# Head B's exponential on VectorE for ten of 64 score tiles of a chunk

**Profiler page.** One profiled execution on the slowest core, in us unless ns is written; L12 is line 12 of the kernel. 1 busy time (PEld: TensorE's weight loads), 2 busy tenths in 40 slices (PEclk: granted clock), 3 DMA queues, 4 the chain that ended last, 5 costly groups with the idle time before them and its releaser, 6 DMA issues.

```text
span 2443.3 us, 68126 instructions; the slowest of 8 cores (2434.0 to 2443.3 us)
## 1 busy us (share of the span) xinstructions
PE 2254.3 (92%) x25937; PEld 1133.9 (46%) x25937; DVE 752.6 (31%) x1701; ACT 2298.2 (94%) x2433; POOL 486.8 (20%) x395
## 2 busy tenths in 40 slices
PE   5998999999999999999999999999999889898998
PEld 2444444444444444544454444444454444444444
DVE  5885322223222322132222322232213212134425
ACT  6987999999999999999999999999999999998982
POOL 2221311122111211131112211121113113212020
PEclk9999999999999999999999999999999999999999
DMA  8887443224322433324332433333344432200012
GB/s 251 273 280 219 133 145 121 103 84 135 124 97 93 136 118 111 109 86 153 110 110 82 131 129 93 94 106 119 120 123 124 152 105 82 50 27 27 36 36 104
DMA packets 101073, 289.18 MB, mean 118 GB/s; under 512 B 26507, under 2 KB 34829, under 8 KB 83734
## 3 DMA queue, kind: packets, MB, share of 16 engines
q1 hardware_dynamic: 96438, 265.43, 32.9%
q0 software_dynamic: 4320, 19.40, 3.6%
HBM read 255.20 MB, written 40.08 MB: 121 GB/s over the span
## 4 chain that ended last, share of the span: by engine, by line
ACT 45%; PE 39%; issue 11%; DVE 2%; DMA 1%; ACTq 1%; SPq 0%; POOL 0%; DVEq 0%; POOLq 0%
ACT PT L1746 42%; PE O L831 12%; PE S L811 11%; PE PR L694 4%; PE VP L739 2%; PE PR L1000 2%; PE PR L850 1%; ACT PT L1639 1%; PE PR L884 1%; DMA x<-xb 1%; ACTq L433 1%; ACT xg L1663 1%; DVE t L1204 1%; PE PR L703 1%; PE PTX L730 1%
## 5 line engine op out<-in xcount | busy, mean ns | idle before, releaser
L1746 ACT ACTIVATE PT<-S,Mb 128x1024 bf16<-128x1024 f32 x2048 | 2081.5, 1168 | 34.9 <-PE S L814 30.5
L811 PE MATMUL S<-Qb,Kb 64*128 64x512 bf16 x2048 | 778.3, 380 | 109.4 <-ACT PT L1746 77.6
L831 PE MATMUL O<-Vb,PT 128*128 128x65 bf16 x16384 | 855.2, 195 | 3.4 <-DVE oqm L1328 2.6
L831 PEld LDWEIGHTS O<-Vb,PT 128*128 128x128 bf16 x16384 | 612.3, 98 | 463.2 <-issue 463.2
L814 PE MATMUL S<-Qb,Kb 64*128 64x512 bf16 x2048 | 794.1, 388 | 0.0
L598 POOL TENSOR_TENSOR t<-sh,sin 128x512 f32<-128x512 f32 x160 | 203.0, 1269 | 1486.9 <-DVE sh L1198 1465.5
L811 PEld LDWEIGHTS S<-Qb,Kb 64*128 64x128 bf16 x2048 | 189.4, 93 | 603.5 <-issue 582.6
L694 PE MATMUL PR<-xg,wkq 128*128 128x512 bf16 x1280 | 427.7, 383 | 1.8 <-ACT xg L1663 1.3
L1198 DVE LOAD_MASK_SELECT sh<-PR x160 | 2.2, 14 | 808.5 <-PE PR L694 799.8
L1000 PE MATMUL PR<-wp_s,xg 128*128 128x256 bf16 x1024 | 183.1, 272 | 16.1 <-DVE t L1204 15.8
L814 PEld LDWEIGHTS S<-Qb,Kb 64*128 64x128 bf16 x2048 | 189.2, 92 | 0.1
(11 more groups left out here) (172 smaller groups left out, 1166.4 us busy)
## 6 DMA issues: line engine op xcount, KB each, us to landing
xg<-xscr SPq DMA_DIRECT2D x112, 1024.0 KB, 5.5
x<-xb SPq DMA_DIRECT2D x64, 512.0 KB, 6.8
cos<-cosK SPq DMA_DIRECT2D x112, 256.0 KB, 5.4
sin<-sinK SPq DMA_DIRECT2D x112, 256.0 KB, 5.6
xscr<-xg SPq DMA_DIRECT2D x16, 1024.0 KB, 6.2
Vb<-vscr SPq DMA_DIRECT2D x28, 520.0 KB, 7.8
xres<-xb POOLq DMA_DIRECT2D x16, 512.0 KB, 3.9
out<-xp SPq DMA_DIRECT2D x16, 512.0 KB, 2.6
```

The source lines that it names most:

```text
L811: e.matmul(s[:, 0:512], k[0:64, kt * 128:(kt + 1) * 128], q[0:64, qc * 512:(qc + 1) * 512], start=True, stop=True, tile_position=(0, 0))
L831: i = e.matmul(OA[ab][:, j * 65:(j + 1) * 65], PT[J % 4][:, ab * 512 + j * 128: ab * 512 + (j + 1) * 128], Vb[h % 2][:, kt * VW + ab * 65: ...
L1746: e.activation(out=PT[J % 4][:], in_=S[J % 2][:], func=AF.Exp, bias=Mb[h % 2][:, qc:qc + 1], scale=LAM).then_inc(exp_done, 1)
```

**Timings so far.**

| What | Value |
|---|---|
| Time, median of 2 | 2447.24 us |
| Profiled execution: time, span | 2444.88 us, 2443.3 us |
| TensorE busy | 2254.3 us (92%) |
| ScalarE busy | 2298.2 us (94%) |
| VectorE busy | 752.6 us (31%) |
| GpSimd busy | 486.8 us (20%) |
| Granted TensorE clock of the cores | 0.993 to 0.998 |

**Reference program.**

```python
x = x + attn(layernorm(x)); x = x + ffn(layernorm(x))

def attn(x):
    q, k, v = (x @ w_qkv) split into 16 heads; q, k = rope(q), rope(k)
    p = softmax(q @ k.T * 0.125)
    return (p @ v) @ w_proj + b_proj

def ffn(x):
    gates = softmax over the two largest of x[:, 0, :] @ Wr.T
    mid = einsum('blh,erh->belr', x, A)
    out = einsum('belr,ehr->belh', mid, Bw)
    return x + einsum('be,belh->blh', gates, out)
```

**Patch.** In the first seven pairs, five units in each chunk take two score tiles each, four steps apart. For these ten tiles ScalarE takes only head A's half. VectorE reads head B's half from PSUM (`lift`), with the bias in the units of an fp32's bits and a floor of zero, as an int32; splits it into exponent and fraction; and makes 2 to the fraction by a polynomial of four coefficients, all on both tiles at once (1,024 columns). The result `PD` goes to the value products of head B, six and seven steps after the second tile's own place in the order. The scores of a step also wait for the lift of the buffer's tile. The tables of sine and cosine are scaled, so that the scores come in units of fp32 bits, and ScalarE's scale and bias follow. The four tiles of the polynomial share SBUF with tiles that are used after them, for which the row `xc_s` is loaded once more. Cut to its core:

```diff
+UNIT_AT = (2, 14, 26, 38, 50)
+GAP = 4
+UNITS = [(ch * KT + b, ch * KT + b + GAP)
+         for ch in range((HP - 1) * NQC) for b in UNIT_AT]
+LIFT = {x: 2 * u + i for u, pair in enumerate(UNITS) for i, x in enumerate(pair)}
+SPLIT = {x1 - 2: u for u, (_, x1) in enumerate(UNITS)}
+MIX = {x1 + 1: u for u, (_, x1) in enumerate(UNITS)}
+PROD = {x1 + 2: u for u, (_, x1) in enumerate(UNITS)}
+FULL = {x1 + 3: u for u, (_, x1) in enumerate(UNITS)}
+LATE = {x1 + 6 + i: (u, i) for u, (_, x1) in enumerate(UNITS) for i in range(2)}
...
 # TensorE: scores(J), outputs(J), the loop
                 wait_pos(e, exp_done, J - 1)
+                if J - 2 in LIFT:
+                    e.wait_ge(lifted, LIFT[J - 2] + 1)
...
-                for ab in range(2):
+                for ab in range(1 if J in LIFT else 2):
...
+            def late_outputs(u, half):
+                h, r = divmod(UNITS[u][half], STEPS)
+                kt = r % KT
+                e.wait_ge(finished, u + 1)
+                for j in range(4):
+                    i = e.matmul(
+                        OA[1][:, j * 65:(j + 1) * 65],
+                        PD[:, half * 512 + j * 128:
+                           half * 512 + (j + 1) * 128],
+                        Vb[h % 2][:, kt * VW + 65:kt * VW + 130],
+                        start=False, stop=False, skip_group_check=True)
+                i.then_inc(late_done, 1)
...
                     outputs(J - 1)
+                if J in LATE:
+                    late_outputs(*LATE[J])
                 if J % KT:
                     outputs(J)
...
 # VectorE
+            def lift(x):
+                n = LIFT[x]
...
+                e.wait_ge(s_done, x + 1)
+                wait_pos(e, finished, n // 2)
+                e.tensor_scalar(
+                    out=ei[:, n % 2 * 512:n % 2 * 512 + 512],
+                    in0=S[x % 2][:, 512:1024], scalar1=Bd[h % 2][:, qc:qc + 1],
+                    scalar2=0.0, op0=ALU.add, op1=ALU.max
+                    ).then_inc(lifted, 1)
+            def split_bits(u):
+                e.wait_ge(lifted, 2 * u + 2)
+                e.tensor_scalar(out=em[:], in0=ei[:], scalar1=FRACTION,
+                                scalar2=ONE, op0=ALU.bitwise_and,
+                                op1=ALU.bitwise_or).then_inc(fractions, 1)
+                e.wait_ge(fractions, u + 1)
+                e.tensor_scalar(out=ei[:], in0=ei[:], scalar1=EXPONENT,
+                                scalar2=None, op0=ALU.bitwise_and
+                                ).then_inc(exponents, 1)
+            def mix(u):
+                m = em.bitcast(F32)
+                e.wait_ge(fractions, u + 1)
+                e.tensor_tensor(out=ey[:], in0=m[:], in1=m[:], op=ALU.mult
+                                ).then_inc(squares, 1)
+                e.wait_ge(squares, u + 1)
+                e.scalar_tensor_tensor(out=m[:], in0=ey[:], scalar=EXP_C,
+                                       in1=m[:], op0=ALU.add, op1=ALU.add
+                                       ).then_inc(mixed, 1)
+            def multiply(u):
+                e.wait_ge(mixed, u + 1)
+                m = em.bitcast(F32)
+                e.scalar_tensor_tensor(out=m[:], in0=ey[:], scalar=EXP_B,
+                                       in1=m[:], op0=ALU.add, op1=ALU.mult
+                                       ).then_inc(multiplied, 1)
+            def finish(u):
+                e.wait_ge(multiplied, u + 1)
+                e.wait_ge(exponents, u + 1)
+                wait_pos(e, late_done, 2 * u)
+                m, x = em.bitcast(F32), ei.bitcast(F32)
+                e.scalar_tensor_tensor(out=PD[:], in0=m[:], scalar=EXP_D,
+                                       in1=x[:], op0=ALU.add, op1=ALU.mult
+                                       ).then_inc(finished, 1)
             for J in range(NIT):
...
+                if J + 2 in LIFT:
+                    lift(J + 2)
...
+                if J in SPLIT:
+                    split_bits(SPLIT[J])
+                if J in MIX:
+                    mix(MIX[J])
+                if J in PROD:
+                    multiply(PROD[J])
+                if J in FULL:
+                    finish(FULL[J])
...
 # ScalarE
-                e.activation(out=PT[J % 4][:], in_=S[J % 2][:], func=AF.Exp,
-                             bias=Mb[h % 2][:, qc:qc + 1], scale=LAM
-                             ).then_inc(exp_done, 1)
+                w = 512 if J in LIFT else 1024
+                e.activation(out=PT[J % 4][:, 0:w], in_=S[J % 2][:, 0:w],
+                             func=AF.Exp, bias=Mb[h % 2][:, qc:qc + 1],
+                             scale=UNIT).then_inc(exp_done, 1)
```

More of the change, by code:

```diff
@@ L1 @@
 import contextlib
+import math
 import ml_dtypes
@@ L14 @@
 BF = ml_dtypes.bfloat16
+I32 = mybir.dt.int32
 LAM = 0.125
 EPS = 1e-5
+SCALE = 1024.0 * math.sqrt(math.log2(math.e))
+UNIT = math.log(2.0) / 2.0 ** 23
+EXP_B, EXP_C, EXP_D, SHIFT = 30.14165919, -17.98628765, 586.44729564, -6.46937994
+EXP_ONE = (127.0 + SHIFT) * 2.0 ** 23
+FRACTION, ONE, EXPONENT = 0x7FFFFF, 0x3F800000, 0x7F800000
 C, H, TPC, G, NB, E, R, D = 1024, 16, 2048, 4, 2, 8, 64, 64
@@ L264, in build_fused @@
             "s_done", "exp_done", "o_done", "recip", "o_free"))
+        lifted, fractions, exponents, squares = (sem(n) for n in (
+            "lifted", "fractions", "exponents", "squares"))
+        mixed, multiplied, finished, late_done = (sem(n) for n in (
+            "mixed", "multiplied", "finished", "late_done"))
         xr_done, xcb_done = sem("xr_done"), sem("xcb_done")
+        d_xcb = sem("d_xcb")
         t_tr, t_ev, p_mm, p_add = (sem(n) for n in (
@@ L286, in build_fused @@
         sel_s, wrT_s = T("sel_s", [E, NE * 128], F32), T("wrT_s", [128, CH * E], F32)
-        xc_s, g_s = T("xc_s", [1, C], F32), T("g_s", [1, C], F32)
         xln0, o0f = T("xln0", [128, CH], BF16), T("o0f", [128, HP], BF16)
         Mb = [T(f"Mb{i}", [128, 8], F32) for i in range(2)]
+        Bd = [T(f"Bd{i}", [128, 8], F32) for i in range(2)]
         kn, m6, m5 = T("kn", [2, NG], F32), T("m6", [2, 8], F32), T("m5", [2, 8], F32)
@@ L308, in build_fused @@
         cls_s = T("cls_s", [128, CH], F32)
+        with contextlib.ExitStack() as pe:
+            ei = pe.enter_context(nc.sbuf_tensor("ei", [128, 1024], I32))
+            em = pe.enter_context(nc.sbuf_tensor("em", [128, 1024], I32))
+            ey = pe.enter_context(nc.sbuf_tensor("ey", [128, 1024], F32))
+            PD = pe.enter_context(nc.sbuf_tensor("PD", [128, 1024], BF16))
+        xc_s, g_s = T("xc_s", [1, C], F32), T("g_s", [1, C], F32)
         xl1 = T("xl1", [128, C], BF16)
@@ L627, in gpsimd_program @@
                     e.dma_start(out=wp_s[:], in_=wproj).then_inc(d_wp, 16)
[L628 to L631, removed]
+                for J in range(STEPS * h, STEPS * h + STEPS):
+                    for name in DONE[J]:
+                        if name[0] in ("K", "Q"):
+                            rotate(h + 1, name[0], name[2])
+            e.wait_ge(finished, len(UNITS))
+            e.dma_start(out=xc_s[:], in_=xc).then_inc(d_xcb, 16)
             group_used(e, HP * NG - 1)
@@ L664, in gpsimd_program @@
                 biased(tt)
-            e.wait_ge(d_xc, 16)
+            e.wait_ge(d_xcb, 16)
             e.tensor_tensor(out=xc_s[:], in0=xc_s[:], in1=bpb[0:1, :],
@@ L1224, in q0_take @@
                 e.tensor_scalar(out=q0bd[hp % 2][:], in0=hsel_s[:],
-                                scalar1=q0c[:, 0:1], scalar2=None,
-                                op0=ALU.mult).then_inc(q0_done, 1)
+                                scalar1=q0c[:, 0:1], scalar2=SCALE,
+                                op0=ALU.mult, op1=ALU.mult
+                                ).then_inc(q0_done, 1)
                 e.wait_ge(q0_done, hp + 1)
@@ L1240, in bounds @@
                 e.tensor_scalar(out=m5[:, 0:5], in0=m6[:, 1:6],
-                                scalar1=m6[:, 0:1], scalar2=None, op0=ALU.mult
+                                scalar1=m6[:, 0:1], scalar2=2.0 ** -40,
+                                op0=ALU.mult, op1=ALU.mult
                                 ).then_inc(bnd_in, 1)
@@ L1526, in gates_soft @@
                                 op0=ALU.mult).then_inc(g_soft, 1)
+            def lift(x):
+                n = LIFT[x]
+                h, r = divmod(x, STEPS)
+                qc = r // KT
+                if r < 8:
+                    e.wait_ge(mb_done, h + 1)
+                e.wait_ge(s_done, x + 1)
[5 more added lines that the diff above has]
+                    ).then_inc(lifted, 1)
@@ L1692, in bound_log @@
                 e.wait_ge(a_seq, na)
-                e.mul(Mb[hp % 2][:, 0:5], bqe[:, 0:5], -LAM
+                e.activation(out=Bd[hp % 2][:, 0:4], in_=bqe[:, 0:4],
+                             func=AF.Copy, bias=EXP_ONE,
+                             scale=-LAM * 2.0 ** 23)
+                e.mul(Mb[hp % 2][:, 0:5], bqe[:, 0:5], -LAM * math.log(2.0)
```

(14 more changed lines are left out.)

**Effect.** New time over old: 1.1525, so slower.

The kernel with the change takes 2818.31 us (median of 11), beside 2447.67 us before: a ratio of 1.1525 (95% interval 1.1489 to 1.1561), so it is slower by about 371 us. Ratios here leave out disturbed runs, so they are not always the quotient of two medians.

A forecast was written before the change was run, and what follows sets the result against it. The prediction took TensorE's own work to bound the stretch, with ScalarE almost equally loaded. From 2447 us it took off 50 us of TensorE's waits for ScalarE and added 20 us of new waits: 2417 us, range 2372 to 2462 us.

The forecast's parts named there:

- The path: Between the first projections and the last head pair, ScalarE and TensorE almost equally loaded; the chain of waits is TensorE work alone.
- The gain of 50 us: In that stretch, TensorE gives back 50 us of its waits for exponentials, as some light stretches still wait for ScalarE.
- the 71.1 us: TensorE's total wait for exponentials over 1,805 us of that stretch; the most it can give back, about 3% of the time.
- ScalarE's relief of 134 us: Half the exponential off 280 of 1,792 tiles, 1168 ns to 688 ns each: ScalarE loses about 280 x 0.48 us.
- VectorE's work, 8.5 us a unit: Two lifts about 1.3 us, six operations on 1,024 columns about 1.2 us each; five units in a chunk of some 64 us.
- The load of about 90%: VectorE, working in order, goes to about 90%: 66% more beside the 25% it has now.
- New waits of 20 us on TensorE: Lifts hold back scores two tiles on, and takes freeing projection banks stand behind 1.2 us operations: 140 units x 0.15 us.
- The way to the other side: VectorE can't keep its place; lifts and takes 0.8 us late per unit, 112 us, total 2509 us; slower by over 2%: 0.13.

**Why the prediction was wrong.**

**The main cause: VectorE's polynomial, in its order, is too late for the step where its result is asked for.** For ten tiles of 64 VectorE now makes head B's exponential, in units of two tiles: it lifts the scores out of PSUM, works out a polynomial on both tiles, and TensorE multiplies the result with the values in late products. From the lift of a unit's second tile to the end of the polynomial VectorE needs about 10 us (10.3 us in one unit read from the trace: 7.8 us of the chain at its mean durations, and the projection takes that stand between). The late value products and the next unit's lift both stand eight steps, about 8 us, after that lift. So TensorE, in order, stood 129 times for the result, 270 us in all, and its work took 103 us longer, at a mean granted clock of 0.92 in place of 0.99: 373 of the 374 us by which the first seven pairs of heads grew. With the five operations between the lifts and the last one left out, the kernel took 2439.84 us, so the whole loss is theirs. With all the work kept and only the two tiles of a unit put next to each other, which leaves eleven steps in place of eight, it took 2563.74 us: some two thirds of the loss are that deadline.

**Taking the wait away is not enough.** With late products that read the preceding unit's result, and so need not stand, the kernel still took 2693.17 us: VectorE's next lift stands behind the same chain, and TensorE's wait for lifts grew from 5.9 to 115.8 us. The chain misses two deadlines at one step, and relieving one shows the other.

**Step by step.**

- The path: the prediction said TensorE and ScalarE are almost equally loaded, and that TensorE's own work bounds the stretch. That held: ScalarE's relief alone did not shorten it.
- The gain of 50 us, taken from the 71.1 us that TensorE waited for ScalarE: there was none. Without the five operations of the polynomial the kernel was 8 to 12 us faster (ratio 0.9951), but the first 1,786 tiles ended when they had before (2073.3 and 2073.0 us, mean of the cores). Most of what it gained came at one place behind them: GpSimd's additions for the last pair start later in the change and no longer slow the VectorE operations that prepare that pair's bounds, for which ScalarE stood 5.7 to 7.1 us on every core before. One wait of 7.1 us in the prediction's 71.1 was this stand. Up to there TensorE's wait for ScalarE hardly fell (64.6 to 59.5 us), and ScalarE's wait for scores grew from 18.3 to 80.6 us. The total of a wait was read as what a faster engine returns, but TensorE's own work was the limit.
- ScalarE's relief of 134 us, 0.48 us a tile: it was 81 us over these 1,786 tiles (1817 to 1736 us busy). The prediction took the difference of two durations, but neighbouring activations overlap: seven full tiles in a row took 7.14 us before, 1.02 us each in place of 1.17.
- VectorE's work, 8.5 us a unit: right (8.50 measured). The load of about 90%: not reached. VectorE was busy 72% of a stretch that had become longer, since it stood for scores (249.9 us before lifts) while TensorE stood for it.
- New waits of 20 us on TensorE, 0.15 us a unit: the step that failed. The change lost 371 us, over 140 units 2.65 us each. The prediction spread VectorE's time over a whole unit's steps and looked at lifts and takes. It never set the chain's length against the eight steps until the late products, where TensorE asks for the chain's end; its own figures, some 7.8 us from a unit's second lift on and a quarter of VectorE's time for its other work, were enough to see that.
- The way to the other side, lifts and takes late by 0.8 us a unit and 2509 us in all, named VectorE's lateness in its order, but without the late products and the clock; the 2.65 us measured are over three times as much.

**What stays open.** With the two tiles adjacent an excess of about 116 us remains, seen in the trace in the main as waits for the projection takes (58.0 in place of 15.8 us) and as a clock of 0.97 (+30 us of busy time). With four such units a chunk in place of five, 15 steps apart, the kernel took 2561.22 us, no less, although VectorE had 218 us less work; what sets a unit's price there was not settled.

**What to carry to other kernels.**

When work moves to another engine, write down for each result the step at which an in-order engine asks for it, and set the whole chain against that gap, with everything that stands between in the producer's order; a mean load below 100% says nothing about it. When one wait is taken away, look at what the late engine does next: here a lift stood at the same step as the late products. Before paying for relief, check on which steps the relieved engine really is the last one: here 81 us less of ScalarE's time returned nothing. And when a run is a little faster, look where in the trace the gain lies: here it came from GpSimd's later start, which the change did not aim at.

**What the runs showed of the hardware.**

**VectorE and GpSimd block each other.** The polynomial's product (L1630, 128x1024 in fp32, two SBUF inputs) took 2.13 us in one unit, starting at 1009.06 us, where its median is 1.23 us. GpSimd's timeline in that stretch:

```profile
1008.84 1.27 POOL L636 TENSOR_TENSOR t<-sh,sin 128x512 f32<-128x512 f32 x1 [15.78 <-DVE sh L1256]
1010.31 2.00 POOL L641 TENSOR_TENSOR Kb<-t 128x512 bf16<-128x512 f32 x1 [0.20 <-POOL t L636]
```

VectorE's product began while GpSimd's first operation ran until 1010.11, and ended at 1011.19, 1.08 us after it. GpSimd's second began at 1010.31 and ended at 1012.31, 1.12 us after VectorE was done. Each looks as if it stood until the other ended and then ran at its full pace. The Trainium skill, "SBUF — State Buffer", section "Who interferes with whom", says that a VectorE instruction with two SBUF inputs contends with a GpSimd instruction that reads SBUF; this trace agrees, with 2.13 us in place of 1.23. In the kernel before, three short VectorE operations beside GpSimd's additions of 128x1024 took 2.24, 2.37 and 2.09 us in place of 0.24, 0.24 and 0.17. Over all units the six operations on 1,024 columns are on average 0.71 us above their medians (0.69, 0.69, 1.22, 1.23, 1.23 and 1.23 us), 100 us in 140 units. No run took this contention away from the polynomial, so its share of the loss was not measured by itself. In the unit whose chain took 10.3 us two operations were longer by 1.35 us together; without that it would, by estimate, still have needed 8.9 us for its eight steps of 8.0.

**A stand can cost more than its length.** After TensorE had stood 4.66 us for the late result, the scores took 0.60 us in place of 0.37 to 0.39, at a granted clock of 0.50, its level of 1.2 GHz; after a stand of 2.44 us that ended at 1013.54 us they took 0.39 us again, at 1.00. The Trainium skill, "TensorE: Matmul & The Clock Gate", section "HAM oscillation — how this bites in real kernels", tells of a kernel whose clock drops in each wait and whose work then starts at the lower one; this trace agrees, with 103 us of added busy time at a mean of 0.92.
